# Constant products on TensorE at the start, a new order of the first two steps, and sorted-row slots freed by the result instead of the store

**Profile.** How to read it: one execution, slowest core, us unless ns; L and a number is a source line. 1 busy time by engine, 2 the same in 40 slices (tenths; PEclk the granted TensorE clock), 3 DMA queues, 4 the chain that set the end, 5 groups by cost and what they waited for, 6 DMA issues and landing times. The chain is left out here.

```text
span 322.6 us, 7728 instructions
## 1 busy us (share of the span) xinstructions
PE 288.2 (89%) x1999; PEld 254.5 (79%) x1999; DVE 243.0 (75%) x873; ACT 218.1 (68%) x518; POOL 209.8 (65%) x320
## 2 busy tenths in 40 slices
PE   0788799999999999999998988997999999989970
PEld 0577698988988989889797786886889888868860
DVE  3517749979899898996878978896778777847750
ACT  3376859887897898878977966652665665546610
POOL 3240182098788987989866777566677774775773
PEclk9999979999999999999999999997999999999997
DMA  7996204024152251021120257735345444354210
GB/s 148 248 335 154 65 1 128 1 65 145 53 154 88 78 163 69 3 82 51 49 86 16 100 145 212 237 118 165 115 115 144 130 113 132 100 145 125 75 45 6
DMA packets 37451, 35.53 MB, mean 110 GB/s; under 512 B 4871, under 2 KB 33802, under 8 KB 37409
## 3 DMA queue, kind: packets, MB, share of 16 engines
q1 hardware_dynamic: 31776, 22.38, 26.6%
q0 software_dynamic: 5344, 12.66, 11.3%
q10 hardware_dynamic: 288, 0.00, 0.0%
HBM read 21.18 MB, written 14.30 MB: 110 GB/s over the span
## 5 line engine op out<-in xcount | busy, mean ns | idle before, releaser
L460 POOL DMA_INDIRECT out<-gate_up,srow x71 | 73.4, 1034 | 37.0 <-issue 31.1
L416 POOL DMA_INDIRECT sorted_rows<-rows,pos x64 | 63.7, 995 | 18.9 <-issue 17.9
L682 ACT ACTIVATE xf_hi<-bank,lnb,lnw 128x256 fp32r<-128x256 f32 (+1 forms) x36 | 20.2, 562 | 43.9 <-PE bank L1387 43.9
L1439 PE MATMUL bank<-down,probsT 128*128 x284 | 38.9, 281 | 1.2 <-DVE gate_up L1151 1.2
L1439 PEld LDWEIGHTS bank<-down,probsT 128*128 128x128 f32 x284 | 35.4, 196 | 2.3 <-issue 2.3
L695 ACT ACTIVATE act_s<-bank,srow 128x256 f32<-128x256 f32 x71 | 33.6, 474 | 4.1 <-PE bank L1412 3.6
L1135 DVE SCALAR_TENSOR_TENSOR n1T<-bank,srow,act_s 128x256 f32<-128x256 f32 x71 | 33.8, 483 | 2.9 <-ACT act_s L695 2.4
L404 POOL TENSOR_SCALAR rows<-x,base_scale,base_bias 128x128 f32<-128x128 f32 x56 | 27.8, 508 | 12.2 <-DVE base_bias L830 12.0
L383 POOL TENSOR_SCALAR n<-x_sb,root,x_bias 128x128 f32<-128x128 f32 x60 | 26.3, 457 | 14.1 <-DVE x_bias L748 14.1
L1307 PE MATMUL bank<-down,hid_s 128*128 128x128 f32 x256 | 33.0, 284 | 0.8 <-DVE first_free L897 0.8
L1307 PEld LDWEIGHTS bank<-down,hid_s 128*128 128x128 f32 x256 | 31.6, 200 | 2.5 <-issue 2.3
(11 more groups left out here) (153 smaller groups left out, 732.5 us busy)
## 6 DMA issues: line engine op xcount, KB each, us to landing
srow<-sorted_rows SPq DMA_DIRECT2D x71, 129.0 KB
x_sb<-in_x SPq DMA_DIRECT2D x16, 256.0 KB, 3.3
ctx_sb<-in_ctx SPq DMA_DIRECT2D x16, 240.0 KB, 3.9
sorted_rows<-filling SPq DMA_DIRECT2D x9, 129.0 KB, 2.2
out<-gate_up,srow POOLq DMA_INDIRECT x71, 2.4
gate_up<-in_L_ffn_gate_w SPq DMA_DIRECT2D x1, 1024.0 KB, 7.8
gate_up<-in_L_ffn_up_w SPq DMA_DIRECT2D x1, 1024.0 KB, 10.3
sorted_rows<-rows,pos POOLq DMA_INDIRECT x64, 2.9
```

Of the source, the lines that this page charges most:

```text
L416: pool.indirect_dma_start(out=scratch, out_offset=bass.IndirectOffsetOnAxis(ap=pos[:, p % 2, t:t + 1], axis=0), in_=rows[:, GROUP * slot + ...
L460: pool.indirect_dma_start(out=out_rows, out_offset=bass.IndirectOffsetOnAxis(ap=srow_i[:, slot, i, TOKEN:TOKEN + 1], axis=0), in_=res[:, n ...
L1439: last = pe.matmul(b_dn2[:, i * H:(i + 1) * H], hidT_r[:, h, i, m * P:(m + 1) * P], down[:, bass.ds(experts[i], 1), m, :].rearrange("p a n ...
```

**Timings so far.**

| | before |
|---|---|
| median of 3 runs | 324.75 us (322.95 to 325.02) |
| profiled execution: its own time | 324.38 us |
| its span in the profile | 322.6 us |
| TensorE matmul busy | 288.2 us, 89% |
| VectorE busy | 243.0 us, 75% |
| ScalarE busy | 218.1 us, 68% |
| GpSimd busy | 209.8 us, 65% |
| matmul busy, 0 to 4 us, 4 to 8 us | 0.00, 0.28 us |
| matmul busy, 8 to 28 us | 16.84 of 20 us |
| matmul busy, 240 to 280 us | 40.00 of 40 us |
| last matmul begins before, span ends | 315 us, 322.6 us |

**Computes.**

```python
def _L0_xattn_ref(queries, keys, values, W_out, b_out):
    scores = jnp.einsum('bqh,bkh->bqk', queries, keys) * (1.0 / math.sqrt(128))
    distr = jax.nn.softmax(scores, axis=-1)
    out = jnp.einsum('bqk,bkh->bqh', distr, values)
    return jnp.einsum('bqh,oh->bqo', out, W_out) + b_out

def _L0_ffn_ref(hidden_states, ...):            # H = 128, I = 256, E = 8
    xf = (_layernorm(hidden_states) * ln_w + ln_b).reshape(-1, 128)
    logits = xf @ router_w
    top_idx = jnp.argmax(logits, axis=-1)
    top_score = jax.nn.sigmoid(jnp.max(logits, axis=-1))
    # routed: for each expert e, over its own tokens, xe = xf * top_score
    #         silu(xe @ gate_w[e]) * (xe @ up_w[e]) @ down_w[e]
    shared = jax.nn.silu(xf @ sh_gate) * (xf @ sh_up) @ sh_down
    return hidden_states + (routed + shared).reshape(b, s, h)

x = x + jnp.tanh(g_xattn[0]) * _L0_xattn_ref(_layernorm(x), ctx, ctx, W_out, b_out)
x = x + jnp.tanh(g_ffn[0]) * _L0_ffn_ref(_layernorm(x), ...)
```

**Modification.** It does six things. TensorE multiplies two constant bf16 tiles into an unused bank 34 times before the first real work and 38 more times between the first pieces of real work. TensorE transposes group 1 before the scores of group 0. ScalarE and VectorE take the work of steps 1 and 2 in another order: maxima of scores before statistics, the first softmax before the next roots, the shared weights' split later. VectorE takes over one `z_norm` of the last step from GpSimd, and the counting of the early tiles is spread over other places in VectorE's program. `result(n)` also copies the token numbers out of the `srow` slot to `res_token`, and `store(n)` reads them there. `load_rows(n)` then waits for the result of pair n-8 and no longer for its store.

```diff
+        res_token = sb("res_token", [P, RES_RING, 2], I32)
@@ load_rows (SyncE)
-                    sp.wait_ge(stored[slot], 32 * (n // PAIR_RING))
+                    sp.wait_ge(t_res, n - PAIR_RING + 1)
@@ GpSimd, step loop and store
-                if pair_live(routed):
+                if pair_live(routed) and pair_live(c):
                     z_norm(2 * routed + 1)
-                        ... IndirectOffsetOnAxis(ap=srow_i[:, slot, i, TOKEN:TOKEN + 1], axis=0),
+                        ... IndirectOffsetOnAxis(ap=res_token[:, n % RES_RING, i:i + 1], axis=0),
@@ ScalarE, step loop
                 if c == 2:
+                    copy_context(a)
                     z_norm(0)
-                    copy_context(a)
                     copy_context(b)
...
+                if c == 1:
+                    softmax_exp(a)
                 if pair_live(c) or pair_live(routed):
                     roots(c)
-                softmax_exp(a)
-                softmax_exp(b)
+                if c > 1:
+                    softmax_exp(a)
+                    softmax_exp(b)
                 copy_values(a)
                 copy_probs(a)
+                if c == 1:
+                    softmax_exp(b)
                 copy_values(b)
-                if c == 1:
-                    weights_hi(E)
                 copy_probs(b)
...
                     copy_n1(2 * c)
+                if c == 1:
+                    weights_hi(E)
@@ VectorE, step loop
                     x_stats(2 * c)
+                else:
+                    tiles_counted(0)
+                if c == 1:
+                    score_max(a)
+                    score_max(b)
+                if c == 2:
+                    x_stats(2 * c + 1)
...
                     shared_hidden(2 * routed, 0, attn)
+                if c == 2:
+                    score_max(a)
+                    shared_hidden(2 * routed, 1, attn)
                 if pair_live(c):
-                    x_stats(2 * c + 1)
+                    if c != 2:
+                        x_stats(2 * c + 1)
                     x_moments(2 * c)
                     x_moments(2 * c + 1)
                     x_square(c)
+                else:
+                    tiles_summed(0)
...
-                score_max(a)
-                score_max(b)
-                if pair_live(routed):
+                if c > 2:
+                    score_max(a)
+                if c > 1:
+                    score_max(b)
+                if pair_live(routed) and c != 2:
                     shared_hidden(2 * routed, 1, attn)
@@ VectorE, result
+                dve.tensor_copy(res_token[:, n % RES_RING, 0:tiles], srow_i[:, slot, 0:tiles, TOKEN])
@@ TensorE
+            def keep_busy(n):
+                for i in range(n):
+                    pe.matmul(banks[6][:, 0:P], ones[:, :], before[:, :], start=True, stop=True)
+            keep_busy(34)
             context_transposes(0)
+            keep_busy(6)
             context_transposes(1)
+            keep_busy(6)
             transposes(0)
+            keep_busy(6)
+            transposes(1)
+            keep_busy(4)
             scores(0, 0)
-            transposes(1)
             scores(1, 0)
             pe.wait_ge(s_small, SMALL)
             pe.transpose(banks[7][:, 0:H], w_out_sb[:, :], ident[:, :]).then_inc(s_woT, 1)
+            keep_busy(8)
...
                 probs_transposes(a)
+                if c == 1:
+                    keep_busy(8)
```

More of the change, by code:

```diff
@@ L460, in store @@
                     pool.indirect_dma_start(
-                        out=out_rows, out_offset=bass.IndirectOffsetOnAxis(ap=srow_i[:, slot, i, TOKEN:TOKEN + 1], axis=0),
+                        out=out_rows, out_offset=bass.IndirectOffsetOnAxis(ap=res_token[:, n % RES_RING, i:i + 1], axis=0),
                         in_=res[:, n % RES_RING, i, :], in_offset=None,
@@ L996, in _, with z_norm @@
             dve.wait_ge(s_const, CONSTS)
+            def z_norm(g):
+                at, q = GROUP * (g % ROW_RING), g // 2
+                dve.wait_ge(s_zb, g + 1)
+                dve.wait_ge(sent[g % ROW_RING], 16 * GROUP * (g // ROW_RING))
+                for j in range(GROUP):
+                    last = dve.tensor_scalar(rows[:, at + j, 0:H], x1[:, g % X1_RING, j, :], root[:, q % 2, PT + j:PT + j + 1],
+                                             z_bias[:, 1, j:j + 1], ALU.mult, ALU.add)
+                last.then_inc(s_z[1], 1)
             def new_roots(c):
@@ L1005, in new_roots @@
                     z_scalars(2 * (c - 2) + 1)
+                    if c == PAIRS:
+                        z_norm(2 * (c - 2) + 1)
                     base_scalars(2 * (c - 2) + 1)
@@ L1062, in _ @@
                 if c == PAIRS:
-                    tiles_counted(0)
-                    tiles_summed(0)
+                    tiles_passed(0)
+                    tiles_placed(0)
                 if pair_live(routed):
@@ L1070, in _ @@
                 z_square(a)
-                if c == 1:
-                    weights_lo(E)
                 if pair_live(routed):
@@ L1081, in _ @@
                 base_scalars(a)
+                if c == 1:
+                    weights_lo(E)
                 z_stats(b)
@@ L1087, in _ @@
             shared_hidden(2 * final - 1, 1, PAIRS)
-            tiles_passed(0)
             xf_rest(2 * final)
@@ L1095, in _ @@
             new_roots(PAIRS + 1)
-            tiles_placed(0)
             places(final - 1)
```

**Forecast.** The prediction took TensorE to bound most of the kernel. Its terms, 6 + 3.6 + 3.8 - 1, gave a gain of 12.4 us and a time of 312.3 us, with a range of 307.5 to 317.5.

**Effect.** Faster: a run takes 3.7% less time than it did.

The changed kernel took 310.16 us, median of 4 runs (309.99 to 310.74); the kernel before, beside it, 324.88 us (322.95 to 325.99). The difference of the medians is 14.7 us, and their quotient is 0.9547. The ratio given for the runs is 0.9628, with a 95% interval of 0.9579 to 0.9677, which would be some 12 us. Why the two differ is not known, so the gain is clear and its size is uncertain by nearly 3 us; the two profiled executions differ by 13.6 us (324.38 and 310.74). The span of the one after is 309.0 us.

The account below looks back on a forecast made before the run.

Parts of the forecast that it names:

- Start: Up to 28 us: the 34 constant products bring TensorE to full speed from the first real product, gaining 6 us.
- Step 2: In step 2: the new order removes TensorE's 1.9 us hidden-product wait and 1.7 us lost to lower clock, gaining 3.6 us.
- Tiles: In the tiles: loads waiting only for a result remove a 2.1 us wait and 1.75 us of clock loss, gaining 3.8 us.
- Cost of the additions: On the path: the inline constant products and 36 small VectorE copies were estimated to cost 1 us.

**Why the prediction held in its total, and where its parts were wrong.**

The kernel became 14.7 us faster by the medians (324.88 to 310.16 us; ratio given 0.9628, interval 0.9579 to 0.9677), where 12.4 us had been forecast. Two things carry it. TensorE reaches full speed much earlier in step 1 of the pipeline, at 9 us for 28, and the new order of work alone brings it at some 14 us: that order, put on the kernel before with nothing else, took 319.97 us for 326.06, ratio 0.9823. And loads of sorted rows no longer wait for stores: that alone took 318.46 us for 325.39, ratio 0.9797. Together these are 6.1 + 6.9 = 13.0 us.

- **Start, forecast 6 us: the size held, the cause named was wrong.** The forecast read, rightly, that TensorE ran at about half speed until 28 us and that this time lay on the path; step 2 begins 6.8 us earlier in the trace. It gave that to the 34 constant products, which were to bring full speed to the first real product. They can do nearly that: alone they saved 4.05 us (321.34 for 325.39 us), with the first four transposes still in 1.06 us and the next four, at 9.1 us, in 0.63. But the changed kernel without any of them took 309.74 us, no more than with them. The swap, transposes of both groups ahead of the scores, had been counted only as hiding a copy. Without the products TensorE works with it without a gap from 10.4 to 15 us, and the speed doubles within the scores. In the old order two gaps of 0.69 us lie there, and the speed stays low to 28 us. The swap came with an earlier softmax and was not run by itself, so the share of each is not shown. The two cures do not add up: step 2 begins 5.65 us earlier with the products alone, 5.6 with the order alone, 6.8 with both.
- **Step 2, forecast 3.6 us: wrong.** The forecast was that a new order of work takes away TensorE's wait of 1.9 us for the hidden product and the half clock behind it, and that both are gained in full. Both did go. But the next wait, for the softmax, took the place of the first with 1.4 us, and TensorE's clock fell to half in another stretch, 24 to 32 us for 40 to 50 us, at the same 1.7 us. From step 2 to step 3 the change won 0.3 us, and with the old order of step 2 put back the kernel lost nothing (median 309.68 us of five runs, 308.12 to 312.29, for 310.16 in another set of runs). The step that failed is the price: a wait and the fall behind it were priced at their length, without asking which wait ends next or whether the clock falls elsewhere. The new fall follows a wait of 1.7 us for VectorE. The kernel before has a like one (1.6 us, below) without a fall behind it, and so has the changed kernel without its constant products, which goes through the whole of step 2 at full clock, in 18.3 us for 19.3. That is one trace; whether the constant products bring the fall is not shown.

```profile
31.25 0.60 PE L1194 MATMUL bank<-ident,ctx_sb 120*128 120x120 f32 x4 [1.61 <-DVE x L771]
```

- **Tiles, forecast 3.8 us: right mechanism, term too small.** The last of 36 pairs of tiles is reached 5.9 us sooner after the first. The wait of 2.1 us and the half clock behind it, priced at 3.8 us, gave 3.2 (pairs 7 to 10 in 10.4 us for 13.6). The sum left out pairs 27 to 30, 8.9 us for 11.7: there a drain of GpSimd's queue, 4.15 us, stands ahead of the stores on which the loads of pairs 28 to 30 waited. The profile of before showed it as two short waits, 0.88 and 0.51 us; the 2.8 us won there are twice their sum. With the old wait put into the changed kernel it took 315.08 us (in another set of runs) for 310.16, and both places slowed down again (pairs 7 to 10 in 11.4 us, pairs 27 to 30 in 11.5).
- **Cost of the additions, forecast 1 us: not seen.** From pair 10 to pair 27 a pair takes 2.95 us before and after, with the token copy in; and the medians with and without the constant products are 0.4 us apart (310.16 and 309.74 us). They come from different sets of runs, so a small cost is not ruled out.
- **Left out of the sum:** from step 8 to the first tiles the changed kernel wins 1.1 us. The counting of early tiles and one `z_norm` were moved there, and the four kernels without the moves take 39.2 to 39.4 us over that stretch, three with them 37.8 to 38.2; but a fourth with them, the changed kernel with the old order of step 2, took 39.4 in its profile, that of its slowest run (315.28 us). The moves were not tried by themselves.

That the total came out near is in part luck: the errors nearly cancel. By the traces it is 6.8 + 0.3 - 0.3 + 1.1 + 5.9, 13.7 us before rounding, against the forecast 6 + 3.6 + 3.8 - 1. Why the clock falls in one of two like thin stretches and not in the other stays open.

**What to carry to other kernels.**

When TensorE's first products take twice their later time, look first for gaps between the early pieces and put work that is ready ahead of work that waits for a copy; try this before adding products of constants, and try each without the other. Free an input slot when its last reader on the compute side is done, and copy out the few words that a store still needs, so that a hiccup of the store queue does not come back as a late load eight steps on. Price the removal of a wait by the wait that ends next, not by its own length. Gains of two changes need not add up or stand alone: with the start alone made faster, the waits for sorted rows grew from 3.5 us to 4.7 and 4.9, and part of the lead was lost until the slots were freed earlier too.

**What the runs showed of the hardware.**

- In these traces the granted clock of the records is no guide before its first recorded change. It stands at 1.00 from 8 to 28 us in the kernel before, while four transposes take 1.06 us there and 0.60 us after 28.6 us. The Trainium skill (TensorE: Matmul & The Clock Gate, "Seeing it yourself") says that these events have been seen to be unreliable on trn2 and are to be cross-checked; the trace agrees.
- Speed won by constant products was not kept by them in one trace. In the changed kernel with the old wait, which has all 72 products, the clock fell again in step 1 in the profiled execution (windows):

```profile
8.00:12.00 4.00, 3.28 (x28) 2.99 (x27) 2.65 (x13) 1.60 (x5) 1.98 (x4) 0.70 1.14 227
12.00:16.00 4.00, 3.90 (x39) 3.72 (x37) 1.31 (x3) 2.95 (x7) 0.00 (x0) 0.87 1.15 269
```

- The same program for step 1 reaches full speed at different times: with the old order and no products the first four transposes at full speed came at 28.6 us in the kernel before and at 22.2 us in the kernel with only the slots freed earlier.
- A product of two 128x128 bf16 constants took 112 ns on average at the beginning (34 in 3.81 us), and 34 of them fitted wholly into the wait for the first context.
- A drain of GpSimd's queue between two indirect DMAs left GpSimd idle for 4.15 us in the kernel before and 4.13 us in the changed one; without it the idle time before the next DMA was mostly 0.30 us.
